# Relative attention: smaller batch pieces, mixing and sums on GpSimd, the activation from exponentials, keys masked from SBUF

**Trace summary.** One profiled execution on the slowest core, in us unless ns is written; L12 is line 12 of the kernel. 1 busy time (PEld: TensorE's weight loads), 2 busy tenths in 40 slices (PEclk: granted clock), 3 DMA queues, 4 the chain that ended last, 5 costly groups with the idle time before them and its releaser, 6 DMA issues.

```text
span 2308.6 us, 32473 instructions
## 1 busy us (share of the span) xinstructions
PE 1957.3 (85%) x11475; PEld 946.1 (41%) x11475; DVE 1683.2 (73%) x3685; ACT 1397.3 (61%) x1653; POOL 1139.0 (49%) x690
## 2 busy tenths in 40 slices
PE   6899999999999999950864799989898888889894
PEld 2334343434343433320642254545454444445452
DVE  4677777777777899799323378878787878787674
ACT  3887868687877768620332266655666565656652
POOL 0898888879796878730785022212122222222220
PEclk9999999999999999975796599989999999999896
DMA  4211001010101010112773599989989898989880
GB/s 108 77 28 31 24 20 34 20 34 18 37 15 30 21 30 21 29 45 54 144 150 62 197 310 340 303 261 285 297 269 316 264 315 260 325 246 311 268 262 10
DMA packets 157291, 338.81 MB, mean 147 GB/s; under 512 B 50470, under 2 KB 110156, under 8 KB 124364
## 3 DMA queue, kind: packets, MB, share of 16 engines
q1 hardware_dynamic: 130252, 195.97, 30.1%
q10 hardware_dynamic: 18432, 134.49, 17.0%
q0 software_dynamic: 8448, 6.30, 2.0%
HBM read 168.14 MB, written 150.21 MB: 138 GB/s over the span
## 4 chain that ended last, share of the span: by engine, by line
PE 38%; DVE 17%; POOL 15%; ACT 11%; DMA 8%; issue 8%; ACTq 0%; DVEq 0%; POOLq 0%
POOL a_S L733 8%; DMA shift_dram<-c_U 7%; PE ps L1530 6%; PE ps L306 6%; PE ps L1508 6%; POOL a_W L738 4%; PE ps L326 4%; PE ps L1546 3%; DVE space L1790 3%; PE ps L262 3%; ACT c_EX L1620 3%; ACT a_S L663 3%; DVE space L1797 2%; PE ps L365 2%; ACT c_U L1608 2%
## 5 line engine op out<-in xcount | busy, mean ns | idle before, releaser
L1435 POOL TENSOR_SCALAR space<-space,c_MX 128x512 f32<-128x512 f32 x128 | 200.0, 1563 | 797.9 <-DVE c_MX L1790 797.9
L733 POOL TENSOR_TENSOR a_S<-a_S 128x1024 f32<-128x1024 f32 x252 | 481.2, 1941 | 197.7 <-ACT a_S L668 197.7
L1790 DVE CUSTOM_DVE_ANT_0 space<-ps,c_SK 128x512 f32<-128x512 f32 x512 | 332.9, 688 | 128.8 <-PE ps L1518 126.8
L1608 ACT ACTIVATE c_U<-ps 128x512 f32<-128x512 f32 x512 | 277.8, 596 | 229.0 <-PE ps L1508 152.9
L473 DVE TENSOR_SCALAR a_S<-ps 128x1024 f32<-128x1024 f32 x256 | 301.0, 1217 | 137.7 <-PE ps L306 137.4
L1620 ACT ACTIVATE c_EX<-ps,eps_cols 128x1024 f32<-128x1024 f32 x256 | 284.7, 1112 | 178.7 <-PE ps L1530 165.4
L1530 PE MATMUL ps<-ident,space 128*128 128x128 f32 x2048 | 290.0, 288 | 64.5 <-ACT c_EX L1620 32.7
L1508 PE MATMUL ps<-c_PM,c_QV 32*128 32x512 f32 x1024 | 332.4, 686 | 12.1 <-ACT c_U L1608 12.0
L1518 PE MATMUL ps<-c_KM,c_QU 32*128 32x512 f32 x1024 | 333.5, 667 | 0.0
L1530 PEld LDWEIGHTS ps<-ident,space 128*128 128x128 f32 x2048 | 240.5, 147 | 220.7 <-issue 155.8
L738 POOL TENSOR_TENSOR a_W<-a_S 128x1024 f32<-128x1024 f32 x124 | 295.9, 2418 | 0.0
(11 more groups left out here) (242 smaller groups left out, 2624.9 us busy)
## 6 DMA issues: line engine op xcount, KB each, us to landing
shift_dram<-c_U ACTq DMA_DIRECT2D x128, 1026.0 KB, 8.8
c_SK<-shift_dram SPq DMA_DIRECT2D x128, 1024.0 KB, 9.3
a_RR<-a_RC SPq DMA_DIRECT2D x256, 64.0 KB, 2.0
e_W<-in_L_ffn_W SPq DMA_DIRECT2D x48, 256.0 KB, 3.4
j_A<-acc_dram SPq DMA_DIRECT2D x32, 256.0 KB, 10.4
acc_dram<-zeros SPq DMA_DIRECT2D x24, 256.0 KB, 3.7
a_QR<-a_R SPq DMA_DIRECT2D x192, 4.0 KB
a_KR<-a_R SPq DMA_DIRECT2D x192, 4.0 KB
```

What stands on the lines that cost most here:

```text
L733: e.tensor_tensor(w, w, w, ALU.mult).then_inc(d.squared, 1)
L1608: e.activation(c.U[:, i, n, 1:T + 1], c.u_ps[n % 2], ACT.Copy).then_inc(c.u_kept, 1)
L1790: e.tensor_tensor_reduce(c.TS[:, s, n, :], c.c_ps[n % 2], c.SK[:, w % NK, n, :], 1.0, -3.0e38, ALU.add, ALU.max, c.MX[:, s, n:n + 1]).then ...
```

**Old kernel.**

- time, median of 3 runs: 2320.46 us (2312.23 to 2321.02)
- the profiled execution's own time: 2310.51 us
- its span: 2308.6 us
- granted TensorE clock, mean: 0.921
- TensorE busy: 1957.3 us (85%)
- VectorE busy: 1683.2 us (73%)
- ScalarE busy: 1397.3 us (61%)
- GpSimd busy: 1139.0 us (49%)

**Reference program.**

```python
xn = (x - mu) / jnp.sqrt(var + 1e-05) * ln_g + ln_b
q, k, v = ...
p = (pe @ Wp).reshape(S, H, dh)
content = jnp.einsum('bihd,bjhd->bhij', q + u_bias, k)
pos = _relative_shift(jnp.einsum('bihd,jhd->bhij', q + v_bias, p))
attn = jax.nn.softmax((content + pos) * scale, axis=-1)
head = jnp.einsum('bhij,bjhd->bihd', attn, v).reshape(B, S, Dm)
...
x = layernorm(x + (head @ Wo + bo))
weights = softmax(x @ gate_w);  fw, fidx = top_k(weights, 2)
e0 = silu(x @ w0.T + b0);  e1 = silu(x @ w1.T + b1)
out = e0 * fw[:, 0:1] * (fidx[:, 0:1] == 0) + e1 * fw[:, 1:2] * (fidx[:, 1:2] == 1)
x = layernorm(x + out)
```

**Patch.**

- The pieces of a batch are cut smaller (moments apart from sums, normalisations and sums; key masks apart from the keys), and no starting piece comes in the first step of a batch.
- The sum of the experts' four buffers moves from VectorE to GpSimd.
- `k0` and `k1` only add the bias, from PSUM into SBUF; `m0` and `m1` make the four masked copies from SBUF.
- The activation x / (1 + exp(-x)) is put together from an exponential on ScalarE (in the table that is already loaded), an addition of one and a product on GpSimd, and a reciprocal on VectorE in between. The Silu instruction and the loads of its table go.
- The mixing of the two branches and the addition of x3 move to GpSimd, in three pieces; for the last batch VectorE does all of it. The closing pieces come in the first half of steps, behind the starting piece. A few that are left of batch 6 go between the last batch's pieces.

The diff, cut to its core (declarations of semaphores and views, and moved waits, are left out; `c.E` is the pair of buffers `c.XT` and `c.Y`, `c.KB` a view of the joined buffer):

```diff

-    begin = ("sum", "sum_dev", "x2", "dev", "xn", "xnt", "q0", "q1", "k0", "k1", "v")
-    finish = ("heads", "out", "y_dev", "x3", "x3t", "f0", "f1", "f2", "f3", "soft", "fexp", "silu", "coef", "mix",
-              "o_dev", "store")
-    before, half, starting, ending = {}, {}, [], []
+    begin = ("sum", "sum_mom", "sum_dev", "x2", "x2_mom", "dev", "xn", "xnt", "q0", "q1", "k0", "m0", "k1", "m1", "v")
+    finish = ("heads", "out", "y_mom", "y_dev", "x3", "x3t", "f0", "f1", "f2", "f3", "soft", "fexp", "coef", "recip")
+    close = ("mul", "mixa", "mixb", "mixc", "o_mom", "o_dev", "store")
+    before, half, starting, ending, closing = {}, {}, [], [], []
     for step in range(WORK + LEAD + 3):
...
             before[step], starting = starting, []
-        half[step, 0] = [starting.pop(0)] if starting else []
-        half[step, 1] = [ending.pop(0)] if ending else []
+        half[step, 0] = [starting.pop(0)] if starting and step % H1 else []
+        masks = [starting.pop(0)] if starting and starting[0][0][0] == "m" else []
+        half[step, 1] = masks + ([ending.pop(0)] if ending else [])
+        if closing:
+            half[step, 0].append(closing.pop(0))
+        if half[step, 1] and half[step, 1][-1][0] == "coef":
+            half[step, 1].append(("one", half[step, 1][-1][1]))
+        if half[step, 1] and half[step, 1][-1][0] == "recip":
+            closing += [(name, half[step, 1][-1][1]) for name in close]
         w = step - LEAD - 2
             ending += [(name, w // H1) for name in finish]
+    if ending:
+        ending.insert(ending.index(("coef", B - 1)) + 1, ("one", B - 1))
+    ending += [(name, B - 1) for name in close]
+    for piece, behind in zip(closing, ("out", "y_dev", "x3t", "f0")):
+        ending.insert(ending.index((behind, B - 1)) + 1, piece)
     first = [(name, 0) for name in begin]
...
             e.wait_ge(c.j_made, J["v", b - 1] + 1)
+            e.wait_ge(c.km_made, 2 * b)
         if b >= 3:
...
         b = step // H1
-        if step % H1 == H1 - 4 and b + 2 < B:
+        if step % H1 == H1 - 2 and b + 2 < B:
             join(b + 2)
...
     e.memset(c.U[:, :, :, 0:1], 0.0).then_inc(c.u_blank, 1)
+    for p in FIRST:
+        add_sums(e, k, c, p)
     for step in range(WORK + LEAD + 3):
...
                 bias_rows(e, k, c, p)
+                add_sums(e, k, c, p)
+                if p[1] < B - 1:
+                    mix(e, k, c, p)
     for p in AFTER:
         bias_rows(e, k, c, p)
+        if p[1] < B - 1:
+            mix(e, k, c, p)
+def add_sums(e, k, c, p):
+    name, b = p
+    if name != "sum":
+        return
+    a = c.A[:, 0]
+    e.wait_ge(c.joined, 64 * (b + 1))
+    e.tensor_tensor(a[:, 0], a[:, 0], a[:, 1], ALU.add)
+    e.tensor_tensor(a[:, 2], a[:, 2], a[:, 3], ALU.add).then_inc(c.sum_step, 1)
+    e.wait_ge(c.sum_step, 2 * b + 1)
+    e.tensor_tensor(a[:, 0], a[:, 0], a[:, 2], ALU.add).then_inc(c.sum_step, 1)
+def mix(e, k, c, p):
+    name, b = p
+    if name == "one":
+        e.wait_ge(c.f_silu, b + 1)
+        for t in range(2):
+            i = e.tensor_scalar(c.E[t][:, :, :], c.E[t][:, :, :], 1.0, None, ALU.add)
+        i.then_inc(c.closed, 1)
+    if name == "mul":
+        e.wait_ge(c.inverted, b + 1)
+        for t in range(2):
+            i = e.tensor_tensor(c.E[t][:, :, :], c.E[t][:, :, :], c.PRE[:, :, t * D:(t + 1) * D], ALU.mult)
+        i.then_inc(c.closed, 1)
+    if name == "mixa":
+        e.wait_ge(c.closed, 5 * b + 2)
+        e.wait_ge(c.coef_made, b + 1)
+        if b:
+            e.wait_ge(c.out_sent, 16 * b)
+        for n in range(NT):
+            e.tensor_scalar(c.FY[:, n, :], c.E[0][:, n, :], c.coef[:, 0, n:n + 1], None, ALU.mult)
+            i = e.tensor_scalar(c.E[1][:, n, :], c.E[1][:, n, :], c.coef[:, 1, n:n + 1], None, ALU.mult)
+        i.then_inc(c.closed, 1)
+    if name == "mixb":
+        e.wait_ge(c.closed, 5 * b + 3)
+        e.tensor_tensor(c.FY[:, :, :], c.FY[:, :, :], c.E[1][:, :, :], ALU.add).then_inc(c.closed, 1)
+    if name == "mixc":
+        e.wait_ge(c.closed, 5 * b + 4)
+        e.tensor_tensor(c.FY[:, :, :], c.FY[:, :, :], c.x3[:, :, :], ALU.add).then_inc(c.closed, 1)

...
         e.wait_ge(c.x3_made, b)
+    if b:
+        e.wait_ge(c.closed, 5 * b - 1)
     for n in range(NT):
...
         if w % H1 == 0 and n == 0:
-            e.wait_ge(c.j_read, J["k1", b] + 1)
+            e.wait_ge(c.km_made, 2 * (b + 1))
         if use >= 2:
...
             e.activation(c.LG[:, :, :], c.LG[:, :, :], ACT.Exp, bias=zero).then_inc(c.f_exps, 1)
-        if name == "silu":
-            e.activation(c.PRE[:, :, :], c.PRE[:, :, :], ACT.Silu).then_inc(c.f_silu, 1)
-            e.preload_act_table_set("natural_log_exp_and_others")
+            for t in range(2):
+                i = e.activation(c.E[t][:, :, :], c.PRE[:, :, t * D:(t + 1) * D], ACT.Exp, scale=-1.0, bias=zero)
+            i.then_inc(c.f_silu, 1)

...
         name, b = p
-        if name == "sum":
-            a = c.A[:, 0]
-            e.wait_ge(c.joined, 64 * (b + 1))
-            e.tensor_tensor(a[:, 0], a[:, 0], a[:, 1], ALU.add)
-            e.tensor_tensor(a[:, 2], a[:, 2], a[:, 3], ALU.add).then_inc(c.sum_step, 1)
-            e.wait_ge(c.sum_step, 2 * b + 1)
-            e.tensor_tensor(a[:, 0], a[:, 0], a[:, 2], ALU.add).then_inc(c.sum_step, 1)
+        if name == "sum_mom":
             e.wait_ge(c.sum_step, 2 * b + 2)
-            moments(e, a[:, 0], c.sum_ln, c.sum_moments, b)
+            moments(e, c.A[:, 0, 0], c.sum_ln, c.sum_moments, b)
         if name == "x2":
             normalise(e, c.A[:, 0, 0], c.x2[:, b % 3], c.sum_ln, c.sum_rstd, c.x2_made, b)
+        if name == "x2_mom":
             e.wait_ge(c.x2_made, b + 1)
...
             side(p)
+            at = 2 + 5 * copy
+            if copy:
+                e.wait_ge(c.km_made, 2 * b + 1)
+            e.tensor_scalar(c.KB, c.j_ps, c.cols[:, at:at + 1], None, ALU.add).then_inc(c.j_read, 1)
+        if name in ("m0", "m1"):
+            copy = int(name[1])
             if b >= 2:
                 e.wait_ge(c.s_made, 4 * H1 * (b - 1))
-            at = 2 + 5 * copy
+            e.wait_ge(c.j_read, J["k0" if copy == 0 else "k1", b] + 1)
             for r in range(NR):
-                t = e.tensor_scalar(c.KM[:, b % 2, copy, r, :], c.j_ps, c.cols[:, at:at + 1], c.mask[:, r:r + 1],
-                                    ALU.add, ALU.mult)
-            t.then_inc(c.j_read, 1)
+                t = e.tensor_scalar(c.KM[:, b % 2, copy, r, :], c.KB, c.mask[:, r:r + 1], None, ALU.mult)
+            t.then_inc(c.km_made, 1)
         if name == "v":
...
                             ).then_inc(c.j_read, 1)
-            e.wait_ge(c.j_read, J[p] + 1)
+        if name == "y_mom":
+            e.wait_ge(c.j_read, J["out", b] + 1)
             if b:
             if b:
-                e.wait_ge(c.mixed_out, 4 * b)
+                e.wait_ge(c.closed, 5 * b)
             normalise(e, c.Y, c.x3, c.y_ln, c.y_rstd, c.x3_made, b)
...
             e.wait_ge(c.coef_step, at + 7)
-            e.tensor_tensor(c.coef[:, 1, :], c.LG[:, :, 1], c.m1[:, :], ALU.mult).then_inc(c.mixed_out, 1)
-        if name == "mix":
-            e.wait_ge(c.f_silu, b + 1)
-            e.wait_ge(c.mixed_out, 4 * b + 1)
-            if b:
-                e.wait_ge(c.out_sent, 16 * b)
-            for n in range(NT):
-                t = e.tensor_scalar(c.FY[:, n, :], c.PRE[:, n, 0:D], c.coef[:, 0, n:n + 1], None, ALU.mult)
-            t.then_inc(c.mixed_out, 1)
-            e.wait_ge(c.mixed_out, 4 * b + 2)
-            for n in range(NT):
-                t = e.scalar_tensor_tensor(c.FY[:, n, :], c.PRE[:, n, D:2 * D], c.coef[:, 1, n:n + 1], c.FY[:, n, :],
-                                           ALU.mult, ALU.add)
-            t.then_inc(c.mixed_out, 1)
-            e.wait_ge(c.mixed_out, 4 * b + 3)
-            e.tensor_tensor(c.FY[:, :, :], c.FY[:, :, :], c.x3[:, :, :], ALU.add).then_inc(c.mixed_out, 1)
-            e.wait_ge(c.mixed_out, 4 * b + 4)
+            e.tensor_tensor(c.coef[:, 1, :], c.LG[:, :, 1], c.m1[:, :], ALU.mult).then_inc(c.coef_made, 1)
+        if name == "recip":
+            e.wait_ge(c.closed, 5 * b + 1)
+            for t in range(2):
+                i = e.reciprocal(c.E[t][:, :, :], c.E[t][:, :, :])
+            i.then_inc(c.inverted, 1)
+        if b == B - 1:
+            mix(e, k, c, p)
+        if name == "o_mom":
+            e.wait_ge(c.closed, 5 * b + 5)
             moments(e, c.FY, c.o_ln, c.o_moments, b)
```

More of the change, by code:

```diff
@@ L1252, in rel_first_buffers @@
     c.y_moments, c.x3_made = sem("c_y_moments"), sem("c_x3_made")
-    c.soft, c.coef_step, c.mixed_out = sem("f_soft"), sem("f_coef_step"), sem("f_mixed_out")
+    c.soft, c.coef_step, c.coef_made = sem("f_soft"), sem("f_coef_step"), sem("f_coef_made")
+    c.inverted, c.closed, c.km_made = sem("f_inverted"), sem("f_closed"), sem("c_km_made")
     c.o_moments, c.o_made = sem("f_o_moments"), sem("f_o_made")
@@ L1268, in rel_second_buffers @@
```

(4 more changed lines are left out.)

**Estimate beforehand.** VectorE pieces beyond a slack of about 1.5 us a step were taken to hold TensorE up. Roughly 10 us gained against 8 us of reciprocals left 2 us in seven batches, some 15 us, less about 10 us in the tail: 2316 us (2285 to 2340).

**After the run.** The edit cost 2.2% of the run time.

The kernel became slower: 2366.47 us (2363.51 to 2371.36, four runs) against 2317.39 us (2312.23 to 2321.02, four runs too) for the kernel before, a ratio of 1.0216 with a 95% interval of 1.0184 to 1.0247. The profiled execution has a span of 2366.8 us, 58 us more than before, at a mean granted clock of 0.917. From ScalarE's first copy of the relative stage to the end it takes 1073.6 us (from 1293.2 us on) against 1021.1 us (from 1287.5 us on), 52.5 us more; the other 5.7 us of this execution lie ahead of that copy and stay unexplained.

The account below looks back on a forecast made before the run.

Parts of the forecast that it names:

- A block on VectorE beyond the slack holds TensorE up: Relative-attention stage: queues run in order over two score banks, so VectorE pieces longer than about 1.5 us a step stall TensorE.
- The reciprocals cost about 8 us a batch: Two added 128x512 reciprocals on VectorE in one half step: 4.1 us each, 8 us in one block, nearly all beyond the slack.
- The moved and cut work gains roughly 10 us a batch: Sums, mixing, table loads and PSUM key masks removed, long pieces cut: counting what exceeds the slack per step, roughly 10 us.
- GpSimd's new work fits into its idle time: The work added to GpSimd was claimed to fit into its idle time; no separate cost was given.
- Silu for exponentials and reciprocals: Per batch, two table loads of 1.28 us leave ScalarE; two reciprocals, estimated at 4.1 us each, come to VectorE.
- The tail loses about 10 us: Last batch, everything exposed: mixing on VectorE with the reciprocals in front and without the table load, about 10 us lost.
- The other way out: Reciprocals on VectorE: if this width ran near one element a cycle, time near 2280 us; no separate chance given.

**Why the prediction missed.**

The forecast was 2316 us, from 2285 to 2340, with a gain of about 2 us a batch and a loss of about 10 us in the tail. The kernel took 2366 us. A batch has 16 steps; a place below is two of them, with its median time. The main cause of the outcome is the pair of 128x512 reciprocals on VectorE, 6.6 us in one block in each batch, beside which TensorE stands idle for 6.15 us: with them alone cut to 128x4, the changed kernel took 2305.5 us beside 2314.6 us for the kernel before (ratio 0.9972), and with them alone added to the kernel before, that took 2374.8 us beside 2316.0 us (ratio 1.025). Either way they are worth 56 to 58 us, the whole of the loss and somewhat more.

- **A block on VectorE beyond the slack holds TensorE up: right.** TensorE was idle for 6.15 us beside 6.56 us of reciprocals, and its clock fell from 1.00 to 0.50 in the pause. The forecast had pointed to two slow steps of the kernel before, at a clock of 0.82; those of the reciprocals ran at 0.83. Of the block next to nothing was hidden.
- **The reciprocals cost about 8 us a batch: about right, by two errors.** An instruction took 3.35 us and not 4.1 us, because the rate taken from one to four elements (7.7 ns each) was too high: 512 took 6.5 ns each. But the block costs about 7 us in its own place for 6.6 us of work, and the batch period that was sampled fell by 8.1 us without it (127.9 to 119.7 us), with the clock at 1.00 there. That the two errors cancel is luck. A wider row stood in the trace of the kernel before, 202 ns for eight elements from PSUM; with the 178 ns for four that is 6 ns an element, from which 512 would be estimated at 3.2 us (kernel before, group of VectorE from 1320 us to the end):

```profile
L1810 DVE RECIPROCAL c_RS<-ps 128x8 f32<-128x8 f32 x64 | 12.9, 202 | 1.5 <-PE ps L1554 1.0
```

- **The moved and cut work gains roughly 10 us a batch: this step failed.** With the reciprocals cut to 128x4 a batch period was 119.7 us against 121.3 us before, 1.6 us. The gains came where they were looked for: the place of the mixing went from 18.6 to 13.0 us, that of the Silu from 18.2 to 16.0 us, and steps 6 to 10 gained 2.0 us, 9.8 us in all. But the forecast put what the moved work costs in its new places at nothing, and there 8.1 us were lost, 1.7 us beside the sums on GpSimd and 6.4 us in steps 10 to 14, at the masks of the keys. The masks of the keys were cut off, yet put in the second half of the step, in front of a finishing piece that reads out the bank which TensorE waits for; TensorE's wait there was 2.24 us in each of six batches. Steps 10 to 14 went from 26.5 us to 34.6 us (32.9 us with the short reciprocals). With all starting pieces one step earlier, which parts the masks from that read-out, the wait was 0.66 us, those steps took 30.5 us, and the kernel 22 us less.
- **GpSimd's new work fits into its idle time: wrong in what follows from it.** The time is there, but its additions slow VectorE down: three subtractions that take 1.28 us took 3.30 us beside the sums, and two steps there went from 13.4 to 15.5 us. With the sums back on VectorE the kernel took about 18 us less (a rough size, as the intervals overlap at their ends), although VectorE had more to do.
- **Silu for exponentials and reciprocals.** The forecast set two table loads against the reciprocals. With Silu put back in place of the exponentials, reciprocals and products the kernel took 2326.6 us: Silu and its tables cost 4.7 us a batch in their place (20.2 against 15.5 us), more than their 3.8 us of ScalarE, but less than the 7.6 us (19.9 against 12.3 us) that the reciprocals cost in theirs.
- **The tail loses about 10 us: right.** From the last application to the values to the end it went from 35.6 to 44.2 us, 8.6 us; with the reciprocals cut to 128x4 it was 37.9 us, so 6.3 us of that are theirs.
- **The other way out, near 2280 us if reciprocals ran near one element a cycle: wrong too.** With nearly no reciprocals the kernel took 2305.5 us. It rested on the same 10 us.

The sum of a batch was thus 10 minus 8 where 1.6 minus 8 belonged; seven batches of that and the tail (8.6 us) are about 53 us, against 52.5 us in the relative stage of the two profiled executions and 49 us between the medians.

The two smaller losses do not add up, and the traces fit a simple reason. Moving the starting pieces one step earlier, alone worth 0.95% of the time, also took the stall at the sums away: their two steps then took 13.4 us, with the sums still on GpSimd, and no less with the sums back on VectorE as well. Both edits on top of the short reciprocals gave about 1.0%, little more than that move alone, and not the 1.75% of the two taken one by one. What stays open is why the sums back on VectorE gain more (18 us) than their own place shows (1.3 us a batch).

**What to carry to other kernels.**

A function put together from cheap ones is priced by its dearest instruction at its full width: extrapolate a rate only from rows wide enough to show it, and set it against what it replaces (here 7.6 us of reciprocals against 4.7 us for Silu and its table loads). Where engines hand each other two banks in order, ask of each cut-off piece not only how long it is but what it now stands in front of: 1.7 us of masks ahead of a read-out raised TensorE's wait for it from 0.66 to 2.24 us. Idle time of GpSimd is not free for two-input additions while VectorE works from SBUF to SBUF: subtractions of 480 ns took up to 1502 ns beside them here.

**What was not expected of the hardware.**

- A 128x512 float32 reciprocal on VectorE took 3.35 us, where adding one to the same tile took 0.42 us there (in the last batch) and 1.48 to 1.50 us on GpSimd.
- A subtraction of 480 ns on VectorE took up to 1502 ns while GpSimd added two tiles in SBUF; GpSimd's own additions of the sums took 1.25 to 1.33 us, two of them 1.48 us.
- A pause of 6.15 us of TensorE was followed by 2.9 us at a granted clock of 0.50 (1.2 GHz), and the eight transposes behind it took 1.94 us in place of 1.09 us; the clock was back at 0.95 in the 4.7 us after that.
